# Expert tiles paired from the second one on, with six gather buffers and one gather for each scatter

### What does this kernel compute?

```python
logits = xn2 @ w_gate
top_vals, top_idx = jax.lax.top_k(logits, 2)
gates = jax.nn.softmax(top_vals, axis=-1)
gates_full = zeros((T, E)).at[arange(T)[:, None], top_idx].add(gates)
def body(acc, p):                        # for each of the 8 experts
    w1, bb1, w2, bb2, g = p              # 192 x 768, 768, 768 x 192, 192, gate
    h = jax.nn.gelu(xn2 @ w1 + bb1, approximate=False)
    return acc + g[:, None] * (h @ w2 + bb2), None
return x + moe_out                       # moe_out: the sum over experts
```

### What does the change do?

The first tile goes through alone, with its second layer ahead of the first pair; pairs then run (1, 2) to (13, 14). Gather buffers go from three to six, all filled at the start, and then one gather follows each scatter, for the tile six further on. Result buffers go from two to four. `up` takes its banks and runs its fillers (matmuls into a bank that is written later) before it waits for its tokens, and two fillers are added there for tile 0.

```diff
-PAIRED = FULL - 2
+PAIRED = FULL - 3
+XR = 6
+YR = 4
-FILL = "... xt:0=11 xt:1=3"
+FILL = "... xt:0=12 h:0=2"
...
             def gather(j):
-                if j >= 3:
-                    full(pool, ("xt", j - 3))
-                    pool.wait_ge(gate_taken, j - 2)
+                if j >= XR:
+                    full(pool, ("xt", j - XR))
+                    pool.wait_ge(gate_taken, j - XR + 1)
...
-            for j in range(5):
-                gather(j)
-            for j in range(0, PAIRED - 2, 2):
-                for k in (j + 5, j + 6):
-                    gather(k)
-                scatter(j)
-                scatter(j + 1)
+            for j in range(XR):
+                gather(j)
+            for j in range(FULL - XR + 1):
+                scatter(j)
+                gather(j + XR)
...
-            gathers(FULL)
-            for j in range(PAIRED - 2, FULL):
+            for j in range(FULL - XR + 1, FULL):
                 scatter(j)
+                if j == FULL - XR + 1:
+                    gathers(FULL)
...
             for j in range(2):
                 take_gate(j)
             weights(2)
+            take_gate(2)
+            weights(3)
             def gated(j):
...
-                if j >= 2:
-                    dve.wait_ge(scattered, 16 * (j - 1))
+                if j >= YR:
+                    dve.wait_ge(scattered, 16 * (j - YR + 1))
...
-            for j in range(0, PAIRED, 2):
+            gated(0)
+            for j in range(1, PAIRED, 2):
                 take_gate(j + 2)
...
             def up(j, halves_first=False):
+                ps = [begin(("h", j, i)) for i in range(2)]
+                keep_busy(ps[0], "h", j)
                 taken(pe, ("xt", j))
...
             turn_tokens(0)
+            up(0)
             turn_tokens(1)
-            up(0)
             turn_tokens(2)
+            up(1)
+            turn_tokens(3)
+            down(0)
...
-            for j in range(0, PAIRED, 2):
+            for j in range(1, PAIRED, 2):
                 up(j + 1)
                 up(j + 2, halves_first=True)
                 turn_tokens(j + 3)
                 turn_tokens(j + 4)
                 down(j)
                 down(j + 1)
-            ahead(PAIRED)
-            down(PAIRED)
+            for j in (PAIRED, PAIRED + 1):
+                ahead(j)
+                down(j)
```

More of the change, by code:

```diff
@@ L156, in schedule @@
                   for i, x in enumerate(s.split(":"))) for s in ORDER.split()]
-FILL = "kvr:0:0=4 kvr:0:1=3 logits:2=3 turn:g:3=5 logits:3=3 rank=6 list=14 xt:0=11 xt:1=3"
+FILL = "kvr:0:0=4 kvr:0:1=3 logits:2=3 turn:g:3=5 logits:3=3 rank=6 list=14 xt:0=12 h:0=2"
 def fillers():
@@ L214, in moe_jobs @@
     out = [("b1",), ("rank",), ("list",)]
-    out += [("xt", 0), ("xt", 1), ("h", 0, 0), ("h", 0, 1), ("xt", 2)]
-    for j in range(0, PAIRED, 2):
+    out += [("xt", 0), ("h", 0, 0), ("h", 0, 1), ("xt", 1), ("xt", 2), ("h", 1, 0), ("h", 1, 1), ("xt", 3), ("y", 0)]
+    for j in range(1, PAIRED, 2):
         out += [("h", j + 1, 0), ("h", j + 1, 1), ("h", j + 2, 0), ("h", j + 2, 1)]
@@ L221, in moe_jobs @@
             out += [("h", j + 1, 0), ("h", j + 1, 1)]
-        if PAIRED + 2 < j + 2 < MT:
+        if FULL <= j + 2 < MT:
             out.append(("xt", j + 2))
@@ L380, in build @@
         base_stored = sem("base_stored")
-        gathered = [sem(f"gathered{i}") for i in range(3)]
+        gathered = [sem(f"gathered{i}") for i in range(XR)]
         scattered = sem("scattered")
@@ L511, in fcarve @@
             return ffn[:, fat[0] - n:fat[0]]
-        XG = [vs_[:, XW * i:XW * (i + 1)] for i in range(3)]
-        YG = [fcarve(C) for _ in range(2)]
+        XG = [vs_[:, XW * i:XW * (i + 1)] for i in range(XR)]
+        YG = [fcarve(C) for _ in range(YR)]
         XT = [fcarve(256).rearrange("p (b t) -> p b t", b=2) for _ in range(2)]
@@ L707, in gather @@
             def gather(j):
-                if j >= 3:
-                    full(pool, ("xt", j - 3))
-                    pool.wait_ge(gate_taken, j - 2)
-                pool.indirect_dma_start(XG[j % 3], None, xh_dram[:, :],
-                                        bass.IndirectOffsetOnAxis(ap=IG[:, j:j + 1], axis=0)).then_inc(gathered[j % 3], 16)
+                if j >= XR:
+                    full(pool, ("xt", j - XR))
+                    pool.wait_ge(gate_taken, j - XR + 1)
+                pool.indirect_dma_start(XG[j % XR], None, xh_dram[:, :],
+                                        bass.IndirectOffsetOnAxis(ap=IG[:, j:j + 1], axis=0)).then_inc(gathered[j % XR], 16)
             def scatter(j):
@@ L721, in scatter @@
                 pool.indirect_dma_start(out[:, :], bass.IndirectOffsetOnAxis(ap=IS[:, j:j + 1], axis=0),
-                                        YG[j % 2], None, compute_op=ALU.add).then_inc(scattered, 16)
-            for j in range(5):
+                                        YG[j % YR], None, compute_op=ALU.add).then_inc(scattered, 16)
+            for j in range(XR):
                 gather(j)
-            for j in range(0, PAIRED - 2, 2):
-                for k in (j + 5, j + 6):
-                    gather(k)
+            for j in range(FULL - XR + 1):
                 scatter(j)
-                scatter(j + 1)
+                gather(j + XR)
             n_used = used(pool)
@@ L979, in _ @@
             turned(2)
-            for j in range(0, PAIRED, 2):
+            gelu(1)
+            turned(3)
+            for j in range(1, PAIRED, 2):
                 gelu(j + 1)
@@ L985, in _ @@
             gelu(PAIRED + 1)
+            turned(FULL)
+            gelu(PAIRED + 2)
             act.wait_ge(index_ready, 1)
@@ L1318, in take_gate @@
             def take_gate(j):
-                dve.wait_ge(gathered[j % 3], 16 * (j // 3 + 1))
+                dve.wait_ge(gathered[j % XR], 16 * (j // XR + 1))
                 e = dve.value_load(EJI[0:1, j:j + 1], min_val=0, max_val=E - 1)
-                CP(LST[:, MT + j:MT + j + 1], XG[j % 3][:, 256:XW][:, bass.ds(e, 1)]).then_inc(gate_taken, 1)
+                CP(LST[:, MT + j:MT + j + 1], XG[j % XR][:, 256:XW][:, bass.ds(e, 1)]).then_inc(gate_taken, 1)
             for j in range(2):
@@ L1339, in gated @@
                 ps = full(dve, ("y", j))
-                freed(STT(YG[j % 2], ps[:, 0:C], LST[:, MT + j:MT + j + 1], GB, ALU.mult, ALU.add), ("y", j))
-            for j in range(0, PAIRED, 2):
+                freed(STT(YG[j % YR], ps[:, 0:C], LST[:, MT + j:MT + j + 1], GB, ALU.mult, ALU.add), ("y", j))
+            gated(0)
+            for j in range(1, PAIRED, 2):
                 take_gate(j + 2)
@@ L1622, in turn_tokens @@
                 keep_busy(ps, "xt", j)
-                pe.wait_ge(gathered[j % 3], 16 * (j // 3 + 1))
-                pe.transpose(ps[:, 0:128], XG[j % 3][:, 0:128], ident)
-                end(pe.transpose(ps[:, 128:256], XG[j % 3][:, 128:256], ident), ("xt", j))
+                pe.wait_ge(gathered[j % XR], 16 * (j // XR + 1))
+                pe.transpose(ps[:, 0:128], XG[j % XR][:, 0:128], ident)
+                end(pe.transpose(ps[:, 128:256], XG[j % XR][:, 128:256], ident), ("xt", j))
             def up(j, halves_first=False):
+                ps = [begin(("h", j, i)) for i in range(2)]
+                keep_busy(ps[0], "h", j)
                 taken(pe, ("xt", j))
@@ L1632, in up @@
                 we, xt = WE[j % 2], XT[j % 2]
-                ps = [begin(("h", j, i)) for i in range(2)]
                 def whole(first):
```

### Where does the old version spend its time?

One profiled execution on the slowest core, in us unless ns is written; L12 is line 12 of the kernel. 1 busy time (PEld: TensorE's weight loads), 2 busy tenths in 40 slices (PEclk: granted clock), 3 DMA queues, 4 the chain that ended last, 5 costly groups with the idle time before them and its releaser, 6 DMA issues.

```text
span 338.8 us, 7332 instructions
## 1 busy us (share of the span) xinstructions
PE 304.0 (90%) x2495; PEld 257.4 (76%) x2495; DVE 198.4 (59%) x529; ACT 187.2 (55%) x491; POOL 82.6 (24%) x88
## 2 busy tenths in 40 slices
PE   8997996689698999999988999999999999999940
PEld 5985784467467696859766788798999999999930
DVE  0734998797997663145666888876244444444240
ACT  1044444924669647668778997224655555555420
POOL 9710002000000102010100001113345666666332
PEclk9999999959979999999999999999999999999995
DMA  7990000000000069169713343223123333333222
GB/s 218 359 319 10 0 3 0 1 0 2 0 0 0 0 216 333 38 175 291 231 45 82 86 116 126 80 61 103 46 41 56 57 56 57 51 53 52 28 28 23
DMA packets 24112, 29.18 MB, mean 86 GB/s; under 512 B 6138, under 2 KB 19818, under 8 KB 24074
## 3 DMA queue, kind: packets, MB, share of 16 engines
q1 hardware_dynamic: 20186, 23.87, 23.5%
q0 software_dynamic: 3888, 4.81, 9.1%
HBM read 23.56 MB, written 5.11 MB: 85 GB/s over the span
## 4 chain that ended last, share of the span: by engine, by line
PE 52%; DVE 14%; DMA 10%; ACT 9%; issue 7%; SPq 3%; POOL 2%; POOLq 1%; DVEq 0%; ACTq 0%
PE banks L1666 7%; DMA out<-ffn 6%; PE banks L1637 6%; PE banks L1505 5%; PE banks L1389 5%; PE banks L1395 4%; PE banks L1390 4%; PE banks L1646 3%; PE banks L1398 2%; ACT patch L901 2%; PE banks L1472 2%; DMA patch<-in_xp 2%; PE banks L1473 2%; PE banks L1549 1%; PE banks L1561 1%
## 5 line engine op out<-in xcount | busy, mean ns | idle before, releaser
L689 POOL TENSOR_TENSOR rs<-va,consts 128x4 f32<-128x4 f32 (+3 forms) x16 | 14.6, 914 | 187.3 <-DVE va L1040 99.3
L972 ACT ACTIVATE ffn<-banks,ffn 128x128 f32<-128x128 f32 x120 | 33.1, 376 | 29.8 <-PE banks L1646 24.4
L721 POOL DMA_INDIRECT out<-ffn x20 | 32.4, 1622 | 37.0 <-DMA out<-ffn 27.5
L1666 PE MATMUL banks<-arena,ffn 128*128 x240 | 41.1, 327 | 0.0
L1666 PEld LDWEIGHTS banks<-arena,ffn 128*128 128x128 f32 x240 | 38.7, 190 | 0.3 <-issue 0.2
L711 POOL DMA_INDIRECT vs<-xh_scratch,ffn x21 | 21.2, 1010 | 18.6 <-issue 8.2
L791 ACT ACTIVATE ht<-banks,chans 128x256 f32<-128x256 f32 (+3 forms) x32 | 16.9, 584 | 10.1 <-PE banks L1445 9.8
L1505 PE MATMUL banks<-rvw,ffn 128*128 128x192 f32 x108 | 19.2, 328 | 1.1 <-ACT ffn L872 1.1
L1338 DVE TENSOR_SCALAR kvrw<-patch,ffn 128x192 f32 x20 | 6.6, 329 | 22.8 <-issue 13.3
L1430 PEld LDWEIGHTS banks<-arena,patch 128*128 128x128 f32 x108 | 17.8, 190 | 1.9 <-issue 1.0
L1430 PE MATMUL banks<-arena,patch 128*128 128x192 f32 x108 | 19.0, 329 | 0.2
(11 more groups left out here) (233 smaller groups left out, 701.3 us busy)
## 6 DMA issues: line engine op xcount, KB each, us to landing
arena<-in_w SPq DMA_DIRECT2D x8, 576.0 KB, 7.6
patch<-in_xp SPq DMA_DIRECT2D x8, 384.0 KB, 6.2
arena<-in_w1a SPq DMA_DIRECT2D x8, 384.0 KB, 7.0
vs<-v_scratch SPq DMA_DIRECT2D x24, 114.8 KB
arena<-in_w1b SPq DMA_DIRECT2D x16, 96.0 KB, 5.8
out<-h SPq DMA_DIRECT2D x1, 864.0 KB
ffn<-in_kfw SPq DMA_DIRECT2D x1, 768.0 KB, 7.8
patch<-in_b SPq DMA_DIRECT2D x1, 768.0 KB, 4.5
```

Of the source, the lines that this page charges most:

```text
L721: pool.indirect_dma_start(out[:, :], bass.IndirectOffsetOnAxis(ap=IS[:, j:j + 1], axis=0), YG[j % 2], None, compute_op=ALU.add).then_inc(s ...
L972: ins = A(HST[j % 2][:, 128 * m:128 * (m + 1)], ps[:, 128 * (m % 3):128 * (m % 3 + 1)], ACT.Gelu, bias=BIAS[j % 4][:, m:m + 1])
L1666: ins = mm(ps[:, 0:C], HST[j % 2][:, 128 * k:128 * (k + 1)], W2[:, bass.ds(e, 1), C * k:C * (k + 1)], start=(k == 0), stop=(k == HB - 1))
```

### How fast was the old version?

| what | us |
|---|---|
| measured, median of three | 341.5 |
| the profiled execution: span | 338.8 |
| TensorE busy in the span | 304.0 |
| one pair of tiles on TensorE (window 248.75 to 257.50: TensorE 8.75 busy, VectorE 3.62, ScalarE 4.82, GpSimd 5.08) | 8.75 |
| last stretch, window 326.00 to 338.80: TensorE 0.00 busy, GpSimd 3.54 | 12.80 |
| idle time of GpSimd ahead of scatters that waited for a scatter's landing (page, part 5) | 27.5 |

### What happened to the run time?

New time over old: 1.0078, so slower.

The changed kernel took 342.99 us (median of 12 runs, 341.58 to 347.9); the kernel before, in 12 runs, 340.33 us. The ratio is 1.0078, with a 95% interval of 1.0051 to 1.0105: slower by 0.8%, about 2.7 us. The profiled execution took 343.8 us with a span of 341.6 us. A span leaves out some 2 us of an execution's time, so the 338.8 us of the profile before, a span too, belong to an execution of some 340.7 us (a run of that kernel with this span took 340.72), which isn't at the low end of its first three times.

What follows compares the result with a forecast made beforehand. The serial scatters were to bound the end, with TensorE's 8.75 us per pair as a floor. A gain of about 1.2 us against 1.5 us from late gathers was summed to about zero: 341.2 us, between 338.6 and 343.6 us.

Steps and rivals of the forecast that it cites:

- What bounds the part: Expert part: TensorE's pairs and serial scatters run side by side; the scatter chain ends last, about 8 us behind TensorE.
- First scatter 2 us earlier, second 0.6 us later: Start of the scatter chain: first some 2 us earlier, gaining nothing itself; second near 254.0 us, 0.6 us later.
- The estimate of 245.1 us for the loop's start: Start of the loop over pairs, after the lone first tile: put at 245.1 us.
- A gain of 1.2 us from start and pace: Scatter chain: start and pace, without late gathers, bring the end about 1.2 us earlier.
- Gathers too late: Gathers issued behind scatters: tokens land about 0.5 us late in every second pair, three times, 1.5 us in all.
- gathers that queue behind scatters: Slow-side rival: gathers queue a microsecond more, TensorE stalls about 0.8 us in seven pairs, 346 us; over 1% slower: 0.11.
- pace of the other intervals: Between scatters: about 4.35 us in place of 4.44, one gather being issued while the scatter flies.

### Why was the prediction wrong?

The prediction said no change, 0.3 us either way: 341.2 us, between 338.6 and 343.6. The 342.99 us lie inside that wide range, but the sum behind it is wrong: measured was a loss of 0.8% (ratio 1.0078, 1.0051 to 1.0105; 2.7 us). The step that failed is the gain of 1.2 us that an earlier start and a faster pace of the scatters were to bring "by that alone", ahead of any cost of late gathers. It did not come, and a scatter's own late landing had no term.

The main cause of the loss is that each gather, issued behind a scatter, lands too late for TensorE. With the tile order of before and the new buffers, gathers behind the scatters gave 343.28 us (ratio 1.0077); the same kernel with each gather one scatter earlier gave 339.86 us (0.9999), and the intervals don't overlap. This cost the prediction had, at 1.5 us, and set it against a gain that wasn't there. With the lone first tile kept, the earlier gather took away 0.3 and 0.8% in two comparisons; the 0.2 to 0.5% that are left stand beside a second scatter that comes 1 us later and one that lands late.

**What bounds the part: right.** TensorE's pairs and the serial scatters run side by side, and the last scatter sets the end. In the changed kernel the chain that ended last follows the scatters from the first one on.

**First scatter 2 us earlier, second 0.6 us later: right in kind, short in size.** Counted from the first gather, the first scatter came at 14.80 us in place of 16.80, the second at 22.23 in place of 21.19: 1.04 us later. The lone tile makes TensorE wait for ScalarE's copies twice (0.25 and 0.88 us), and the second scatter needs the first pair's results. The estimate of 245.1 us for the loop's start, given without its working, was 0.4 us short: the loop started 13.22 us behind the first gather (243.20 − 229.98), which is 245.47 us on the clock of the profile before. The same 22.2 us stood in all five profiles with the lone tile.

**A gain of 1.2 us from start and pace: the step that failed.** The scatters were to come every 4.35 us in place of 4.44. Two of them are 8.70 us, which is less than the 8.75 us that the prediction itself gave as the least for a pair on TensorE; and 18 intervals shortened by 0.09 us, less the 0.6 us, are a gain of 1.0 and not 1.2. Measured, the intervals between scatters that neither a late gather nor a late landing disturbed were 4.39 and 4.41 us in two profiles of the changed kernel, which gives back 0.7 and 0.5 us in place of 1.6. The step can be read by itself where gathers are in time: the changed kernel with each gather one scatter earlier, and no wait of TensorE for gathered rows, should have been 1.2 us faster than before. It took 341.78 us in one set of runs and 340.52 us in another, ratios of 1.0050 (1.0024 to 1.0076) and 1.0022 (0.9993 to 1.0050): slower by some 0.7 to 1.7 us, and neither interval reaches down to a gain of 1.2 us, a ratio of 0.9965. Its seventh scatter landed late and cost 1.0 and 1.2 us in its two profiles; without that, its expert part would still have been 0.5 and 0.8 us longer than before.

**Gathers too late: the right mechanism, and about the right price.** The prediction had TensorE wait 0.5 us in every second pair, three times, 1.5 us. In the first profile of the changed kernel it waited in three pairs, every second one, for 0.81, 1.28 and 1.03 us, and these pairs cost it about 4 us beyond 8.75 us each; in the second profile it waited twice, 0.40 and 0.97 us. The arithmetic took a gather's landing as a constant, 5.2 us behind the start of the scatter ahead of it. In the first profile it was 5.35, 4.80 and 5.99 us: the two longest had an instruction load in flight, and in the case of 4.80 us the scatter ahead had started late, behind one that landed late. TensorE's loss reached the scatters only in part. Two intervals between scatters, both behind the last wait, took 5.29 and 5.03 us in the first profile and 5.31 and 5.06 in the second, together 1.4 and 1.5 us over 4.44 each. That the total agrees with 1.5 us is partly luck, as neither the number nor the size of the waits was the one forecast. Over whole executions with the lone tile, the earlier gather was worth 0.8% on the same chip (342.63 to 340.52 us) and 0.3% in the other pair of runs (ratios 1.0078 and 1.0050, with intervals that overlap): 1 to 3 us.

**A term that was missing: late landings.** The prediction named gathers that queue behind scatters as the way to the slow side, but put no price on a scatter's own late landing. The changed kernel's eighteenth scatter took 4.98 to 5.04 us to land in both of its profiles, in place of some 3.6, with a load of 16 KB beside it, and in one of them the fifth took 5.53 us. With earlier gathers it was the seventh, in both profiles, at 4.62 and 4.84 us. No run takes the late landings away by themselves, so what they cost is read from the intervals behind them. In the one profile of the kernel before no scatter was late; whether that holds for its other executions is not known.

Put together, the growth of the expert part (first gather to last scatter, 101.14 us before) in the two profiles of the changed kernel and the two with each gather one scatter earlier, in us:

| term | forecast | changed, 1st | changed, 2nd | earlier gathers, 1st | earlier gathers, 2nd |
|---|---|---|---|---|---|
| second scatter | +0.6 | +1.04 | +1.03 | +1.03 | +1.03 |
| pace of the other intervals | −1.6 | −0.73 | −0.49 | −0.58 | −0.24 |
| intervals behind late gathers | +1.5 | +1.44 | +1.49 | 0 | 0 |
| intervals behind late landings | none | +3.25 | +1.31 | +0.98 | +1.19 |
| sum | +0.5 | +4.99 | +3.34 | +1.43 | +1.98 |

The prediction rounded its terms to about zero and came to 341.2 us, 0.3 us below the kernel before, though they add up to a loss of 0.5 us (0.3 with its own gain of 1.2). The profiles are single executions, so the medians need not show the same sums.

What stays open: the lone tile's own cost lies between 0.2 and 0.5% by ratio (1.0022 and 1.0050 with the lone tile and early gathers, 0.9999 without), while with late gathers both orders came out alike (1.0078 and 1.0077), so the two costs don't simply add. Which engine's program causes a given load was not settled: 64 waits put into TensorE's program left the eighteenth scatter late, and the fifth changed without them too. That the same scatter was late in each profile of one order of gathers (the eighteenth in all three, the seventh in both) speaks for a place set by the programs and not for chance, but no run tested it.

### What carries over to other kernels?

A prefetch that is issued behind a serial transfer inherits that transfer's delays: more buffers help only if the issue order uses them early. Here six buffers with the gather one scatter earlier gave TensorE another interval of slack, some 4.4 us, and took the waits away. A serial chain should be priced with its late landings too and not only with the usual one, and a first result brought forward is worth nothing if the second one comes later. A gain that a sum counts on should be checked against the limits that the same sum states: 4.35 us for a scatter did not fit 8.75 us for a pair.

### What did the runs show of the hardware?

The profiles count instruction loads among the packets of the 16 DMA engines that move the data (23 loads of 16 KB on queue q8 in the changed kernel). In the packet records of all eight profiles there are 160 scatters; from the first packet's start to the last one's end their rows took about 1.06 us as a rule. Of the 119 with no instruction load of 8 or 16 KB in flight during that time, none took more than 1.12 us; of the 41 with one 12 took more than 1.3, between 1.33 and 2.44 us. So a load does not make a scatter late each time, but every late one had a load beside it. In the expert part a load of 16 KB took 0.9 to 1.6 us. The Trainium skill, "DMA: Bandwidth & Descriptors", section "SWDGE vs HWDGE vs iDMA", says that a DMA engine serves its queues in turn; the records fit that, in that only a few packets of a transfer come late, but they don't say which engine carried the load, so this was not shown directly.
